# A gated scan and mixture-of-experts block: fronts of later tiles ahead, constants on ScalarE's queue, the first tile's second norm by halves

## The diff under test

The constants are loaded from ScalarE's queue and no longer behind the first tile of x; x of tile 2 is loaded ahead of two weight groups; the two small bias copies are issued by GpSimd. The first tile's products are transposed half by half, its residual, second statistics, norm and transposes are done by halves, into accumulators of their own. The front of tile t + 2 is now transposed in the up stage of tile t, and its scan begins before the low part of the next norm is made; exp, statistics and products of later tiles move with it. In tile 0 ScalarE scales the second group of h by its shares in place of VectorE. ScalarE's table load for gelu stands ahead of the copies of the third group of h, and the weight copies of the last tile's up stage are placed elsewhere.

```diff
+Y_AFTER, NORM_AFTER = [6, 5, 5], [9, 8, 8]
...
+        def y_ps(t, part, a, b):
+
+            return down_ps[:, 1 + part if t == 0 else 1, a * P:b * P]
+
+        def norm_ps(t, part, a, b):
+
+            if t == 0:
+                return hT_ps[:, part, (a - 2 * part) * P:(b - 2 * part) * P]
+            return down_ps[:, 2, a * P:b * P]
...
             load_x(0)
-            sp.dma_start(sm[:, :], smalls).then_inc(small_in, 16)
             load_ctx(0)
             load_x(1)
             load_ctx(1)
             sp.dma_start(bd_raw[:, :], bias_down).then_inc(bd_in, 16)
             load_down(0)
+            load_x(2)
+            load_down(2)
+            load_down(1)
             sp.dma_start(bu_raw[:, :], bias_up).then_inc(bu_in, 16)
-            load_down(2)
-            load_x(2)
-            load_down(1)
             load_ctx(2)
             load_up(0)
             load_up(1)
...
                 for half in range(2):
                     pe.wait_ge(p_done, half + 1)
                     front_part(0, half, 1)
-                for half in range(2):
                     pe.wait_ge(pv_done, half + 1)
                     front_part(0, half, 0).then_inc(pT_done, 1)
 
-            def transpose_front(t, half):
-
-                pe.wait_ge(nd_done, NC * (t - 1) + 2 * half + 2)
+            def transpose_front(t):
+
                 pe.wait_ge(pv_done, parts_to(t))
-                front_part(t, half, 1)
-                front_part(t, half, 0).then_inc(pT_done, 1)
+                for half in range(2):
+                    pe.wait_ge(nd_done, NC * (t - 1) + 2 * half + 2)
+                    front_part(t, half, 1)
+                    front_part(t, half, 0).then_inc(pT_done, 1)
...
                 for part, (a, b) in enumerate(CUTS[t]):
                     pe.wait_ge(y_done, cuts_to(t, part))
                     for c in range(a, b):
-                        last = nc.tensor.transpose(down_ps[:, 1, c * P:(c + 1) * P], nd[:, t % 2, c, 0, 0:P], ident)
-                last.then_inc(yT_done, 1)
+                        last = nc.tensor.transpose(y_ps(t, part, c, c + 1), nd[:, t % 2, c, 0, 0:P], ident)
+                    if part + 1 >= len(CUTS[t]) - len(PARTS[t]) + 1:
+                        last.then_inc(yT_done, 1)
 
             def transpose_normed(t):
-                pe.wait_ge(norm_done, t + 1)
                 if t >= 1:
                     pe.wait_ge(gelu_done, NG * (t - 1) + 3)
-                for c in range(NC):
-                    last = nc.tensor.transpose(down_ps[:, 2, c * P:(c + 1) * P], normed[:, c * P:(c + 1) * P], ident)
-                last.then_inc(normT_done, 1)
+                for part, (a, b) in enumerate(PARTS[t]):
+                    pe.wait_ge(norm_done, parts_to(t, part))
+                    for c in range(a, b):
+                        last = nc.tensor.transpose(norm_ps(t, part, c, c + 1), normed[:, c * P:(c + 1) * P], ident)
+                    last.then_inc(normT_done, 1)
...
             def transpose_h(t, g):
                 j = NG * t + g
-                pe.wait_ge(scale_done, j + 1)
+                if (t, g) == (0, 1):
+                    pe.wait_ge(scale_act_done, 1)
+                else:
+                    pe.wait_ge(scale_done, j + 1 if j < 1 else j)
...
             pe.wait_ge(small_in, 16)
-            keep_warm(4)
+            keep_warm(8)
             transpose_first()
...
             down_low(0, 0)
-            transpose_front(1, 0)
-            transpose_front(1, 1)
+            transpose_front(1)
             down_low(0, 1)
             down_high(0, 2)
             down_low(0, 2)
             transpose_h(0, 1)
-            for i in range(PER_G):
-                up_plain(0, i)
-            transpose_shares(0)
-            transpose_h(0, 2)
-            up_plain(0, 3)
-            up_plain(0, 4)
-            transpose_y(1)
-            for i in range(5, 8):
-                up_plain(0, i)
-            transpose_normed(1)
-            up_plain(0, 8)
-            for t in range(1, NT):
-                for g in range(NG):
-                    if g == 1 and t + 1 < NT:
-                        transpose_front(t + 1, 0)
-                        transpose_front(t + 1, 1)
-                    down_high(t, g)
-                    down_low(t, g)
-                transpose_h(t, 1)
+            for t in range(NT):
+                if t >= 1:
+                    for g in range(NG):
+                        down_high(t, g)
+                        down_low(t, g)
+                    transpose_h(t, 1)
                 if t < SPLIT_UP:
                     for i in range(PER_G):
                         up_plain(t, i)
                     transpose_shares(t)
                     transpose_h(t, 2)
-                    up_plain(t, 3)
-                    up_plain(t, 4)
+                    for i in range(3, Y_AFTER[t]):
+                        up_plain(t, i)
                     transpose_y(t + 1)
-                    for i in range(5, 8):
+                    up_plain(t, Y_AFTER[t])
+                    if t + 2 < NT:
+                        transpose_front(t + 2)
+                    for i in range(Y_AFTER[t] + 1, NORM_AFTER[t]):
                         up_plain(t, i)
                     transpose_normed(t + 1)
-                    up_plain(t, 8)
+                    for i in range(NORM_AFTER[t], NH):
+                        up_plain(t, i)
                 else:
                     up(t, 0)
                     transpose_shares(t)
                     transpose_h(t, 2)
-                    if t + 1 < NT:
-                        transpose_y(t + 1)
                     up(t, 1)
-                    if t + 1 < NT:
-                        transpose_normed(t + 1)
                     up(t, 2)
...
-                for a, b in PARTS[t]:
+                for part, (a, b) in enumerate(PARTS[t]):
+                    act.wait_ge(normT_done, parts_to(t, part))
                     nc.scalar.activation(n_hi[:, a:b, :].rearrange("p c n -> p (c n)"),
-                                         down_ps[:, 2, a * P:b * P], ACT.Copy).then_inc(n_hi_done, 1)
+                                         norm_ps(t, part, a, b), ACT.Copy).then_inc(n_hi_done, 1)
...
+            def scale_h(t, g):
+                j = NG * t + g
+                act.wait_ge(gelu_done, j + 1)
+                act.wait_ge(gate_step, GS * t + GS)
+                for i in range(PER_G):
+                    e = PER_G * g + i
+                    last = nc.scalar.activation(act_h[:, g, i, :], act_h[:, g, i, :], ACT.Copy,
+                                                scale=share[:, t, e:e + 1])
+                last.then_inc(scale_act_done, 1)
...
+            nc.scalar.dma_start(sm[:, :], smalls).then_inc(small_in, 16)
             nc.scalar.preload_act_table_set(EXP_TANH)
             act.wait_ge(small_in, 16)
             nc.scalar.activation(th2[:, :], sm[:, O_GX:O_GX + 2], ACT.Tanh).then_inc(tanh_done, 1)
             nc.scalar.preload_act_table_set(LN_EXP)
+            nc.scalar.activation(rate[:, :], sm[:, O_TD:O_TD + NC], ACT.Exp).then_inc(decay_step, 1)
+            act.wait_ge(decay_step, 1)
+            nc.scalar.activation(decay[:, :], rate[:, :], ACT.Exp, scale=-1.0).then_inc(decay_step, 1)
             exp_k(0)
-            nc.scalar.activation(rate[:, :], sm[:, O_TD:O_TD + NC], ACT.Exp).then_inc(decay_step, 1)
             act.wait_ge(u_split, 2)
             nc.scalar.activation(s_old[:, :], s_old[:, :], ACT.Exp, scale=-1.0).then_inc(scales_done, 1)
-            act.wait_ge(decay_step, 1)
-            nc.scalar.activation(decay[:, :], rate[:, :], ACT.Exp, scale=-1.0).then_inc(decay_step, 1)
             nc.scalar.activation(s_new[:, :], s_new[:, :], ACT.Exp).then_inc(scales_done, 1)
             act.wait_ge(decay_step, 2)
             decay_rows(0)
...
             down_high(0, 0)
             reciprocals(0, 1)
             down_high(0, 1)
-            act.wait_ge(bd_zero, 1)
-            place_bias(0, bd_hi, bd_hi_done)
-            place_bias(1, bd_lo, bd_lo_done)
-            act.wait_ge(bu_in, 16)
-            act.wait_ge(bu_zero, 1)
-            nc.scalar.activation(bu[0:KB, :], bu_raw[:, :], ACT.Copy).then_inc(bu_hi_done, 1)
             down_high(2, 0)
...
+            act.wait_ge(bu_in, 16)
+            act.wait_ge(bu_zero, 1)
+            nc.scalar.activation(bu[0:KB, :], bu_raw[:, :], ACT.Copy).then_inc(bu_hi_done, 1)
             scan_copy(1, 0)
             scan_copy(1, 1)
             gelu(0, 0)
             gate_tanh(0)
             gelu(0, 1)
+            scale_h(0, 1)
             h_out(0, 0)
             gelu(0, 2)
             nc.scalar.preload_act_table_set(LN_EXP)
             h_out(0, 1)
             reciprocals(1, 0)
             reciprocals(1, 1)
+            exp_k(2)
+            nc.scalar.preload_act_table_set(GELU_TANH)
             shares_copy(0)
             h_out(0, 2)
-            exp_k(2)
-            nc.scalar.preload_act_table_set(GELU_TANH)
```

(156 more changed lines are left out.)

## The program it belongs to

```python
def step(carry, kv_t):          # k = layernorm(x), v = ctx, along the sequence
    aa, bb, pp = carry
    kt, vt = kv_t
    ww = u + kt
    q = jnp.maximum(pp, ww)
    y_t = (jnp.exp(pp - q) * aa + jnp.exp(ww - q) * vt) / (jnp.exp(pp - q) * bb + jnp.exp(ww - q))
    ...
x = x + jnp.tanh(g_xattn[0]) * wkv(time_decay, time_first, layernorm(x), ctx)
n = layernorm(x)                # (tokens, 512)
logits = n @ gate_w.T           # 8 experts
rw, sel = jax.lax.top_k(jax.nn.softmax(logits), 2)
combine = ...                   # the two shares, scattered over the experts
h = gelu(jnp.einsum('td,ebd->teb', n, wd) + bd) * combine[:, :, None]
expert_out = jnp.einsum('teb,edb->td', h, wu) + combine @ bu
shared = gelu(n @ ws_d.T + bs_d) @ ws_u.T + bs_u
x = x + jnp.tanh(g_ffn[0]) * (expert_out + shared)
```

## Baseline

| | before |
|---|---|
| median of 3 runs | 101.72 us (101.5 to 101.78) |
| the profiled execution's own time | 102.01 us |
| its span on the slowest core | 100.2 us (cores 99.2 to 100.2) |
| granted TensorE clock, mean | 0.998 to 1.000 on all cores |
| TensorE (PE) busy | 84.4 us, 84% |
| VectorE (DVE) busy | 67.2 us, 67% |
| ScalarE (ACT) busy | 59.7 us, 60% |
| GpSimd (POOL) busy | 13.5 us, 13% |
| the chain that ended last, by engine | PE 47%, DVE 25%, ACT 12%, issue 6%, DMA 4%, POOL 3% |

### Profiler output for the unedited kernel

How to read it: one execution, slowest core, us unless ns; L and a number is a source line. 1 busy time by engine, 2 the same in 40 slices (tenths; PEclk the granted TensorE clock), 3 DMA queues, 4 the chain that set the end, 5 groups by cost and what they waited for, 6 DMA issues and landing times.

```text
span 100.2 us, 1367 instructions; the slowest of 8 cores (99.2 to 100.2 us)
## 1 busy us (share of the span) xinstructions
PE 84.4 (84%) x435; PEld 65.0 (65%) x435; DVE 67.2 (67%) x167; ACT 59.7 (60%) x118; POOL 13.5 (13%) x32
## 2 busy tenths in 40 slices
PE   0099986899986997689999697999996989999960
PEld 0079985779973552289975234999652369998840
DVE  5633999789799987076997875489937643733220
ACT  5098685996939600916369593483999993341100
POOL 3100101840020004000100210023000233200000
PEclk9999999999999999999999999999999999999999
DMA  2999999979206830003000000201930059970002
GB/s 95 148 302 282 295 343 333 351 221 204 43 0 147 254 125 0 0 0 111 0 0 0 0 0 0 87 17 37 199 79 0 0 118 199 262 162 2 0 0 105
DMA packets 3452, 11.32 MB, mean 113 GB/s; under 512 B 411, under 2 KB 566, under 8 KB 3446
## 3 DMA queue, kind: packets, MB, share of 16 engines
q1 hardware_dynamic: 2834, 8.09, 26.3%
q0 software_dynamic: 576, 3.15, 15.5%
q10 hardware_dynamic: 36, 0.01, 0.0%
HBM read 7.04 MB, written 1.05 MB: 81 GB/s over the span
## 4 chain that ended last, share of the span: by engine, by line
PE 47%; DVE 25%; ACT 12%; issue 6%; DMA 4%; POOL 3%; SPq 0%; DVEq 0%; ACTq 0%; POOLq 0%
PE down_ps L288 8%; PE down_ps L295 7%; PE down_ps L303 7%; PE up_ps L344 6%; PE front_ps L233 4%; DVE nd L683 4%; DMA sm<-smalls 4%; DVE xs L712 3%; DVE bn L717 3%; DVE recip L704 3%; PE hT_ps L317 3%; POOL rs L905 2%; DVE nd L702 2%; DVE nd L706 2%; ACT nd L450 2%
## 5 line engine op out<-in xcount | busy, mean ns | idle before, releaser
L344 PE MATMUL up_ps<-wu_raw,h_all 128*128 128x512 f32 x54 | 25.1, 592 | 0.0
L228 PE MATMUL up_ps<-sm 128*128 128x128 f32 x90 | 11.7, 290 | 4.8 <-DMA sm<-smalls 4.8
L228 PEld LDWEIGHTS up_ps<-sm 128*128 128x128 f32 x90 | 11.3, 205 | 4.8 <-DMA sm<-smalls 4.8
L344 PEld LDWEIGHTS up_ps<-wu_raw,h_all 128*128 128x128 f32 x54 | 9.6, 190 | 7.3 <-issue 7.2
L288 PE MATMUL down_ps<-wd_hi,n_hi 128*128 128x384 f32 (+1 forms) x48 | 11.1, 353 | 1.5 <-ACT n_hi L469 1.3
L303 PE MATMUL down_ps<-wd_lo,n_hi 128*128 128x384 f32 (+1 forms) x48 | 11.4, 345 | 0.0
L683 DVE TENSOR_TENSOR_SCAN nd<-decay_row,nd 128x516 f32<-128x516 f32 x8 | 9.8, 1230 | 2.0 <-ACT nd L450 1.7
L480 ACT ACTIVATE act_h<-down_ps 128x384 f32<-128x384 f32 x12 | 5.9, 492 | 8.8 <-DVE lg L742 6.1
L288 PEld LDWEIGHTS down_ps<-wd_hi,n_hi 128*128 128x128 f32 x48 | 8.3, 188 | 3.7 <-issue 3.7
L295 PE MATMUL down_ps<-wd_hi,n_lo 128*128 128x384 f32 (+1 forms) x48 | 10.5, 340 | 0.0
L295 PEld LDWEIGHTS down_ps<-wd_hi,n_lo 128*128 128x128 f32 x48 | 8.5, 188 | 0.0
(11 more groups left out here) (96 smaller groups left out, 139.8 us busy)
## 6 DMA issues: line engine op xcount, KB each, us to landing
wu_raw<-w_up SPq DMA_DIRECT2D x3, 768.0 KB, 13.3
wu_lo<-wu_raw POOLq DMA_DIRECT2D x3, 768.0 KB, 6.9
wd_raw<-w_down SPq DMA_DIRECT2D x2, 768.0 KB, 10.4
xs<-x SPq DMA_DIRECT2D x4, 256.0 KB, 5.5
cv<-ctx SPq DMA_DIRECT2D x4, 256.0 KB, 5.8
out<-xs SPq DMA_DIRECT2D x4, 256.0 KB, 2.6
wd_raw<-w_down SPq DMA_DIRECT2D x1, 784.0 KB, 7.6
wd_lo<-wd_raw POOLq DMA_DIRECT2D x1, 768.0 KB, 6.2
```

The source lines that it names most:

```text
L228: nc.tensor.matmul(up_ps[:, 0:P], ident, ident, start=True, stop=True)
L344: mm = nc.tensor.matmul(up_ps[:, :], h_all[:, i, :], wu_raw[:, i, :], start=(i == 0), stop=(i == NH - 1))
```

## Timing with the edit

Faster: a run takes 1.1% less time than it did.

The changed kernel takes 100.95 us, the median of five executions (99.87 to 101.07), against 101.72 us (101.5 to 101.78). The ratio is 0.9893, with a 95% interval of 0.9862 to 0.9923: about 0.8 us less, where 3.7 us less were forecast.

A forecast was written before the change was run, and what follows sets the result against it. A serial chain over all engines was taken to bound the start, TensorE the kernel from 21 us on. Gains of 1.2 + 1.3 + 0.9 + 0.3 = 3.7 us gave 98.0 us, range 96.8 to 99.7 us.

The forecast's parts named there:

- The tiles: Tile 0 to 1, 1 to 2, 2 to 3: waits filled or shortened, 1.3, 0.9 and 0.3 us less.
- The single terms: Tile 0 to 1: 1.3 us, table load early; 1 to 2: 0.9 us, transposes fill waits; 2 to 3: 0.3 us, weight copy.
- The third group of h: First tile's up stage: TensorE's next wait, for h scaled behind VectorE's scans, comes only 0.4 to 0.6 us earlier.
- The norm by halves: Start: halving residual and norm hides about 0.4 and 0.2 us; tile 2's statistics before the norm cost about 0.6 us.
- The hold of 0.4 us by tile 1's product ahead of two weight residues: Start: tile 1's product, placed before two weight residues, occupies TensorE for some 0.4 us, counted as a loss.
- From their own queue I expect 0.6 us less: Start: constants, landing 3.61 us after their issue behind x, were to land 0.6 us sooner from a separate queue.
- The first scan starts about 1.0 us earlier: Start: with first transposes by halves and ScalarE's decay work moved, the first scan begins about 1.0 us before 9.55 us.
- The 0.4 us for transposes by halves: Start: transposing the first tile's products half by half was one reason given for the scan's 1.0 us gain; not priced separately.
- The last stage keeps its length: End of the kernel: the last stage is unbroken matmuls, so its duration was to stay unchanged.
- The named way to a slower kernel: Every tile: moved scans and fronts hold VectorE's and ScalarE's in-order queues about 1 us each, 102.5 us; slower given 0.06.

## Review

### Why the prediction was right or wrong

The forecast was 98.0 us (96.8 to 99.7 us), from 3.7 us less; measured were 100.95 us, 0.8 us less. The direction was right, the size wrong by 2.9 us, and the time lay above the range. The main cause: the change gains 3.0 us in the tiles, and two things that the forecast did not hold take most of it back, a start that is later instead of earlier and a TensorE clock that falls to 0.81 in the last stage. By size the start comes first: the first down matmuls were to come 1.0 us earlier and came 0.67 us later, a miss of 1.7 us; the last stage was to keep its length and took 1.35 us more; the tiles gave 0.3 us more than forecast. Together that is 2.7 of the 2.9 us.

**The tiles, right.** Expected were 2.7 us between the down stage of tile 0 and that of tile 3 (3.7 us in all less the 1.0 us at the first down matmuls): a table load that no longer stands before n_hi, front transposes that fill waits, h scaled by ScalarE, a weight copy out of the way of a gelu. Measured were 2.98 us in the mean of the cores (60.82 to 57.84 us). TensorE's wait for n_hi went from 1.3 to 0.8 us, those for the normed tiles from 2.2 to 1.1 us, those for y from 2.6 to 2.0 us, that for h from 1.3 to 0.4 us. The single terms hold too, and not only their sum. Taken where the forecast took them, from one tile's third group of h to the next one's, they were to be 1.3, 0.9 and 0.3 us; in the mean of the cores the stretches went from 20.07 to 18.84 us, from 19.48 to 18.40 us and, in the profile with the constants put back, in which no clock fell, from 18.19 to 17.79 us: 1.2, 1.1 and 0.4 us.

**The third group of h, right in kind.** It was said to be scaled behind VectorE's scans, to hold TensorE next, and to come 0.4 to 0.6 us earlier. On the slowest core VectorE scales that group at 33.70 us (32.96 us before), and TensorE waits 0.4 us for it; so it comes 0.74 us later, and 0.6 us of that is the start that it inherits (first down matmuls at 21.80 instead of 21.22 us).

**The norm by halves, right in sum.** Halves of the residual and the norm were to save 0.6 us and tile 2's statistics ahead of the norm to cost 0.6 us. From the first scan to the first down matmuls it took 11.67 us before and 11.62 us after, so they cancel as forecast; what each was by itself was not measured. The hold of 0.4 us by tile 1's product ahead of two weight residues was 0.47 us (four matmuls in 1.36 us instead of 0.89 us).

**"From their own queue I expect 0.6 us less", wrong in sign.** This is the step that failed first: the constants were to land sooner from ScalarE's queue. The constants and x are now issued together and both land later: x is read at 4.39 instead of 3.67 us, the constants at 4.58 instead of 4.14 us, in the mean of the cores, and on the slowest core x is at 4.98 us. That one move put into the old kernel made it slower, 102.69 against 101.99 us (ratio 1.0087, 1.005 to 1.0125), and with the constants put back behind x the changed kernel read x at 3.57 us. The move also lets ctx be issued 0.47 us sooner (at 1.17 us, not at 1.64 us); which of the two holds x up is open. The Trainium skill, on the page "DMA: Bandwidth & Descriptors", section "Issuing engines are not separate DMA queues", says that DMAs of different engines run on the same 16 DMA engines and interleave, and that using several saves only the time to issue; by that rule x has to share those engines with the constants when these no longer stand behind it, and the traces agree with a later x: 0.7 us.

**"The first scan starts about 1.0 us earlier", wrong by 1.7 us.** It starts 0.72 us later in the mean (9.82 against 9.10 us). Of the 1.0 us, 0.6 us were the landing above. The 0.4 us for transposes by halves were held up by the eight warming calls in the same change, matmuls into an accumulator that nobody reads (four before), to which the forecast gave no price: with the constants put back they still started at 7.33 us, and with four calls at 6.32 us, which brought the scan forward from 9.07 to 8.61 us. So 0.46 us of the loss at the start are the warming calls. It is less than the 1.01 us by which the transposes came sooner, because behind four calls the first two transposes took 0.69 us on every core and behind eight about 0.4 us on five of eight. On the same chip a kernel with the old start reached its scan at 8.91 us; without both faults the change gains 0.3 us there.

**"The last stage keeps its length", wrong by 1.35 us.** Its matmuls took 15.89 us instead of 14.54 us on the slowest core, since the granted clock fell to 0.81 about 4 us into it, on a pair of cores that so became the slowest. Of nine executions of the changed kernel on two occasions eight had this. The Trainium skill, on the page "TensorE: Matmul & The Clock Gate", Part 1, tells of a peak-current limiter that takes a die to 13/16 of the clock under dense matmuls on three of its cores. The level agrees (0.81), the extent does not: here pairs of cores fall while the other pair of the same die keeps 1.00, and the measurement decides.

Part of this is shown and part is open. The chip matters: on one of them none of 47 executions of five kernels fell, and there the changed kernel with the constants put back took 99.08 us; on another the same program fell in 4 of 4 and took 100.87 us. The new order of the tiles matters: on that second chip the kernel before fell in 6 of 19, and on a third it fell in 3 of 13 beside 4 of 4 of the changed kernel. The constants' queue is not needed for it, since the 4 of 4 on the second chip had them behind x. TensorE's busy share alone does not bring it: with its waits filled by matmuls of the identity with itself the old kernel was busy for 39.2 of the 40 us before the last stage and fell in 0 of 10 on the second chip, while about 0.8 us more of waiting ahead of each of two down stages brought the changed kernel to 3 of 10 there. What in the order brings it stays open; in particular, no run filled the waits with matmuls on real data.

**The named way to a slower kernel** was that scans and fronts moved ahead would hold VectorE's and ScalarE's queues before n_lo, the gelus and the shares, about 1 us in every tile. Nothing of it is seen: each stretch from one down stage to the next is shorter, 21.81 to 21.01 us, 19.40 to 18.40 us and 19.61 to 18.43 us.

The parts add up on the slowest core: the first down matmuls start 0.6 us later (21.22 to 21.80 us), the last down stage starts 2.5 us earlier (82.39 to 79.89 us), and 1.35 us are lost behind it, which leaves 1.15 us in the last matmul's end and 1.0 us in the span (100.2 to 99.2 us).

### What to carry to other kernels

A small load that everything waits for need not get faster on a queue of its own if a larger one is needed at the same time: here both landed later, the large one by 0.7 to 0.9 us. Look also at what else moves up in the list that it leaves. Warming matmuls ahead of real ones are in the chain as soon as the real ones become ready sooner; count them again with each change. When waits between stages of dense matmuls are taken out, look at the granted clock of every core in several executions and on more than one chip before the gain is believed.

### What was not expected of the hardware

- With a 73 KB load issued together with a 256 KB load, instead of 0.4 us behind it in the same list, and the next 256 KB load issued 0.47 us sooner for it, the first large one was read 0.7 to 0.9 us later in the mean of the cores (3.67 to 4.39 us, and 3.67 to 4.55 us in the old kernel with this move alone). The scatter between the cores went from 0.9 us (3.27 to 4.14 us) to 1.4 us (3.56 to 4.98 us) in the one and stayed 0.9 us (4.05 to 4.94 us) in the other.
- In the profiled executions the granted clock fell to 0.81 in pairs of neighbouring cores, (0,1), (2,3), (4,5) or (6,7), one to three pairs at a time and with the other pair of a die at full clock in some, and one pair is enough for the slowest core.
- On a chip that shows the fall, the old kernel with TensorE busy for 39.2 of 40 us, its waits filled with matmuls of the identity, had it in 0 of 10 executions, and the same kernel with 36.6 us busy in these 40 us in 6 of 19.
